# Four GNN layers with residual norms: layers 2 and 3 and the edge weights of layer 4 in one program, on rows normalised edge by edge

### What is the reference?

```python
def _layernorm(x, axis=-1, eps=1e-05):
    m = jnp.mean(x, axis=axis, keepdims=True)
    v = jnp.var(x, axis=axis, keepdims=True)
    return (x - m) / jnp.sqrt(v + eps)

# layer 2 (L1_gnn): norm = rsqrt(degree + 1)
x1 = x * norm[:, None]
agg = segment_sum(x1[col], row) + x1
x = _layernorm(x + (norm[:, None] * agg @ W.T))
# layer 3 (L2_gnn)
x = _layernorm(x + (segment_sum(x[src], dst) @ W.T + b))
# layer 4 (L3_gnn), 4 heads of 32
ft = (x @ W.T).reshape(N, H, D)
a = einsum('ehd,ehd->eh', ft[src], ft[dst]) / sqrt(D)
sa = softmax of a over the edges with the same dst
x = _layernorm(x + (segment_sum(ft[src] * sa, dst) + x))
```

### What was edited?

Layer 2's sums and norm, layer 3's sums and norm and the edge weights become one program, `convolutions`, without barriers between them; window buffers and chunk buffers no longer share memory. Layer 3's source rows are gathered from layer 2's table before its normalisation (`u1`), right behind layer 2's scatter, and normalised at the edge: a square and a root on ScalarE, a reduction, a reciprocal and a multiplication on VectorE for each window. The edge weights gather both ends from layer 3's table before its normalisation (`x2`); bias, squares and reductions are done for each group of 512 edges, first for the source ends and then for the destination ends, and both reciprocal roots go into the logits and weights. The node's own epsilon comes through a table in HBM that is written at the start of the first layer's sums (a store of 12544 pieces of 8 numbers), and gathered by 196 indirect DMAs of one number a row during the first layer's output pass.

```diff
+    eps_table = nc.dram_tensor("eps_table", (NPAD, 1), FP32, kind="Internal").ap()
...
         with nc.sbuf_tensor("l1_rows", [P, EDGE_COLS, D], FP32) as l1_rows:
             base_pass(nc, locals(), x1n_t, u1_t, l1_rows)
-            sum_and_norm(nc, locals(), "l1", u1_all, lambda m: chunked(x2_t)[m, :, :], W1cT, 1, l1_rows, None,
-                         eps_rows=eps_deg)
-        with nc.sbuf_tensor("l2_rows", [P, EDGE_COLS, D], FP32) as l2_rows:
-            sum_and_norm(nc, locals(), "l2", x2_all, lambda m: chunked(x3_t)[m, :, :], W2cT, 0, l2_rows, eps_col,
-                         gather=True, bias=bL2_all)
-        with (nc.sbuf_tensor("l3_rows", [P, EDGE_COLS, D], FP32) as l3_rows,
-              nc.sbuf_tensor("weight", [P, EDGE_COLS, HEADS], FP32) as weight):
-            edge_weights(nc, locals(), x3_all, l3_rows)
-            sum_and_norm(nc, locals(), "l3", x3_all, lambda m: node_rows(out, m, rows_of(m)), half_centre, 0, l3_rows,
-                         eps_quarter, weight=weight)
+            with nc.sbuf_tensor("weight", [P, EDGE_COLS, HEADS], FP32) as weight:
+                convolutions(nc, locals(), l1_rows)
+                sum_and_norm(nc, locals(), "l3", x3_all, lambda m: node_rows(out, m, rows_of(m)), half_centre, 0, l1_rows,
+                             eps_quarter, weight=weight)
...
         @block.scalar
         def _(act):
+            with nc.allow_non_contiguous_dma(reason="one number a node"):
+                act.dma_start(g["eps_table"].rearrange("(m p j) o -> p m (j o)", p=P, j=J),
+                              g["eps_deg"][:, :].rearrange("p (m j) -> p m j", j=J)).then_inc(eps_out, 16)
             act.wait_ge(raw_zero, 1)
...
+        @block.gpsimd
+        def _(pool):
+            for e in range(g["EDGE_COLS"]):
+                c = e % WIN
+                wait(pool, eps_in[c], 16 * (e // WIN))
+                pool.indirect_dma_start(
+                    g["eps_edge"][:, e:e + 1], None, g["eps_table"],
+                    bass.IndirectOffsetOnAxis(ap=g["far_end"][:, 0, e:e + 1], axis=0)).then_inc(eps_in[c], 16)
```

More of the change, by code:

```diff
@@ L1451, in first_layer_out @@
         z_in = [sc.sem(f"z_in{l}") for l in range(LOADS)]
+        eps_in = [sc.sem(f"eps_in{c}") for c in range(WIN)]
         r_ready, turned = sc.sem("r_ready"), sc.sem("turned")
@@ L1465, in _ @@
             nn.load_and_store(sp, CHUNKS, load, lambda m: g["at"](outv, m))
+        @block.gpsimd
[6 more added lines that the diff above has]
+                    bass.IndirectOffsetOnAxis(ap=g["far_end"][:, 0, e:e + 1], axis=0)).then_inc(eps_in[c], 16)
+            for c in range(WIN):
+                pool.wait_ge(eps_in[c], 16 * g["WINDOWS"])
         @block.scalar
@@ L1626, in sum_and_norm @@
     CUT = 5
[L1627 to L1660, removed]
@@ new lines, in load, with store @@
+    def load(self, sp, m, sums):
+        l = m % self.SLOTS
+        wait(sp, self.stored[l], 16 * (m // self.SLOTS))
+        turns = sp.value_load(self.g["sort_need"][0:1, sums.side, m:m + 1], min_val=16, max_val=16 * sums.turns)
+        for c in range(WIN):
+            sp.wait_ge(sums.added[c], turns)
+        sp.dma_start(self.tb[l], self.view[m, :, :]).then_inc(self.t_in[l], 16)
+    def store(self, sp, m):
+        l = m % self.SLOTS
+        sp.wait_ge(self.y_dve, m + 1)
+        sp.wait_ge(self.y_act, m + 1)
+        to = self.result(m)
+        sp.dma_start(to, self.tb[l][0:to.shape[0], :]).then_inc(self.stored[l], 16)
@@ new lines, in all_stored, with on_act, square, root @@
+    def all_stored(self, eng):
+        for l in range(self.SLOTS):
+            eng.wait_ge(self.stored[l], 16 * len(range(l, self.g["CHUNKS"], self.SLOTS)))
+    def on_act(self, act):
+        nc = self.nc
+        def square(m):
+            if self.bias is not None:
+                act.wait_ge(self.u_ready, m + 1)
+            else:
+                act.wait_ge(self.t_in[m % self.SLOTS], 16 * (m // self.SLOTS + 1))
+            wait(act, self.raw_ready if self.eps_rows is not None else self.total_ready, m - 1)
+            nc.scalar.activation(self.sq[m % 2], self.tb[m % self.SLOTS], ACT.Square).then_inc(self.sq_ready, 1)
+        def root(m):
+            l = m % self.SLOTS
+            act.wait_ge(self.total_ready, m + 1)
+            wait(act, self.rstd_ready, m - self.SLOTS + 1)
+            if self.eps_rows is None:
+                root = nc.scalar.activation(self.std[l][:, :], self.total[l][:, :], ACT.Sqrt, bias=self.eps_at[:, 0:1],
+                                            scale=1.0 / D)
+            else:
+                root = nc.scalar.activation(self.std[l][:, :], self.total[l][:, :], ACT.Sqrt, scale=1.0 / D)
+            root.then_inc(self.std_ready, 1)
+        def apply(m):
+            l = m % self.SLOTS
+            act.wait_ge(self.rstd_ready, m + 1)
+            for j in range(self.CUT, J):
+                last = nc.scalar.mul(self.tb[l][:, j * D:(j + 1) * D], self.tb[l][:, j * D:(j + 1) * D],
+                                     self.rstd[l][:, j:j + 1])
+            last.then_inc(self.y_act, 1)
+        chunks = self.g["CHUNKS"]
+        square(0)
+        for m in range(chunks):
+            if m + 1 < chunks:
+                square(m + 1)
+            root(m)
+            if m:
+                apply(m - 1)
+        apply(chunks - 1)
@@ L1662, in by_row, with on_dve, shift, measure @@
+    def on_dve(self, dve):
+        nc, SLOTS, CUT = self.nc, self.SLOTS, self.CUT
         def by_row(flat_tile):
             return flat_tile.rearrange("p (j f) -> p j f", f=D)
+        def shift(m):
+            l = m % SLOTS
+            dve.wait_ge(self.t_in[l], 16 * (m // SLOTS + 1))
+            nc.vector.tensor_tensor(by_row(self.tb[l]), by_row(self.tb[l]),
+                                    self.bias[:, :].unsqueeze(1).to_broadcast([P, J, D]), ALU.add
+                                    ).then_inc(self.u_ready, 1)
+        def measure(m):
+            l = m % SLOTS
+            dve.wait_ge(self.sq_ready, m + 1)
+            wait(dve, self.std_ready, m - SLOTS + 1)
+            if self.eps_rows is None:
+                nc.vector.tensor_reduce(self.total[l][:, :], by_row(self.sq[m % 2]), AXX, ALU.add
+                                        ).then_inc(self.total_ready, 1)
+            else:
+                wait(dve, self.total_ready, m - 1)
+                nc.vector.tensor_reduce(self.raw_total[m % 2][:, :], by_row(self.sq[m % 2]), AXX, ALU.add
+                                        ).then_inc(self.raw_ready, 1)
+                dve.wait_ge(self.raw_ready, m + 1)
+                nc.vector.tensor_tensor(self.total[l][:, :], self.raw_total[m % 2][:, :],
+                                        self.eps_rows[:, m * J:(m + 1) * J], ALU.add).then_inc(self.total_ready, 1)
+        def scale(m):
+            l = m % SLOTS
+            dve.wait_ge(self.std_ready, m + 1)
+            wait(dve, self.y_act, m - SLOTS + 1)
+            nc.vector.reciprocal(self.rstd[l][:, :], self.std[l][:, :]).then_inc(self.rstd_ready, 1)
+            dve.wait_ge(self.rstd_ready, m + 1)
+            body = by_row(self.tb[l])[:, 0:CUT, :]
+            nc.vector.tensor_tensor(body, body, self.rstd[l][:, 0:CUT].unsqueeze(2).to_broadcast([P, CUT, D]),
+                                    ALU.mult).then_inc(self.y_dve, 1)
+        chunks = self.g["CHUNKS"]
+        if self.bias is not None:
+            shift(0)
+        for m in range(chunks):
+            if self.bias is not None and m + 1 < chunks:
+                shift(m + 1)
+            measure(m)
+            if m:
+                scale(m - 1)
+        scale(chunks - 1)
@@ L1665, in _, with sum_and_norm @@
+def sum_and_norm(nc, g, tag, table, result, WT, side, rows, eps_at, weight):
+    CHUNKS = g["CHUNKS"]
+    with Scope(nc, "sum_" + tag) as sc:
+        arena = sc.sb("arena", [P, max(EdgeSums.ROOM, ChunkNorm.ROOM)])
+        psum = sc.ps("psum", [P, 6, 512])
+        sums = EdgeSums(nc, g, sc, "s", table, WT, side, rows, arena, [psum[:, b, :] for b in range(6)])
+        norm = ChunkNorm(nc, g, sc, "n", table, result, arena, eps_at)
+        block = sc.block()
         @block.sync
         def _(sp):
[L1667 to L1679, removed]
-            for m in range(CHUNKS):
[L1681 to L1692, removed]
+            for w in range(sums.windows):
+                sums.load_keys(sp, w)
+            sp.wait_ge(sums.sums_ready, sums.windows)
+            for m in range(CHUNKS):
+                norm.load(sp, m, sums)
+                if m >= norm.LAG:
+                    norm.store(sp, m - norm.LAG)
+            for m in range(CHUNKS - norm.LAG, CHUNKS):
+                norm.store(sp, m)
@@ L1694, in _ @@
+            norm.all_stored(sp)
         @block.gpsimd
         def _(pool):
[L1696 to L1710, removed]
-                wait(pool, added[c], 16 * (e // WIN))
-                pool.indirect_dma_start(table, bass.IndirectOffsetOnAxis(ap=own[:, side, e:e + 1], axis=0),
```

(147 more changed lines are left out.)

400 lines of the change are left out of this document (207 added, 193 removed).

### What did one profiled run look like?

One profiled execution on the slowest core, in us unless ns is written; L12 is line 12 of the kernel. 1 busy time (PEld: TensorE's weight loads), 2 busy tenths in 40 slices (PEclk: granted clock), 3 DMA queues, 4 the chain that ended last, 5 costly groups with the idle time before them and its releaser, 6 DMA issues. The chain is left out here.

```text
span 4786.3 us, 52042 instructions
## 1 busy us (share of the span) xinstructions
PE 2911.3 (61%) x14066; PEld 2015.0 (42%) x14066; DVE 2650.3 (55%) x5889; ACT 2030.0 (42%) x4005; POOL 2736.0 (57%) x2281
## 2 busy tenths in 40 slices
PE   7976788899999944449999400990000444559500
PEld 4545788544444433339965200550000444435300
DVE  4559955433333388878853577331699211154567
ACT  4540000255555488883322566221466111112467
POOL 7726666455555500017768850778883777738860
PEclk9887989899999955559999755995555566679755
DMA  9973468533333299889966899334999122225799
GB/s 345 403 309 60 78 175 237 184 133 139 134 136 136 97 355 332 329 306 399 401 190 90 230 361 353 103 100 61 241 350 318 52 53 53 53 45 90 190 362 393
DMA packets 419487, 1002.50 MB, mean 209 GB/s; under 512 B 71180, under 2 KB 180294, under 8 KB 419226
## 3 DMA queue, kind: packets, MB, share of 16 engines
q1 hardware_dynamic: 233138, 779.50, 44.1%
q0 software_dynamic: 170912, 167.33, 18.5%
q10 hardware_dynamic: 15176, 52.71, 2.8%
HBM read 585.87 MB, written 413.42 MB: 209 GB/s over the span
## 5 line engine op out<-in xcount | busy, mean ns | idle before, releaser
L1712 POOL DMA_INDIRECT x<-l_rows,sort_own x392 | 654.4, 1669 | 191.5 <-issue 113.4
L1727 PE MATMUL sum_l_p_T<-sum_l_arena,l_rows 128*128 128x512 f32 (+3 forms) x1176 | 371.2, 456 | 331.0 <-DVE sum_l_arena L1825 323.5
L1563 POOL DMA_INDIRECT l_rows<-x1n,far_end x196 | 223.4, 1140 | 531.8 <-POOLq L262 472.4
L1783 ACT ACTIVATE sum_l_arena<-sum_l_arena 128x1024 f32<-128x1024 f32 x294 | 310.4, 1056 | 402.8 <-DVE sum_l_arena L1835 233.2
L1727 PEld LDWEIGHTS sum_l_p_T<-sum_l_arena,l_rows 128*128 128x128 f32 x1176 | 211.1, 193 | 571.2 <-DVE sum_l_arena L1825 324.1
L767 POOL DMA_INDIRECT h<-l_rows,l_oi x196 | 344.9, 1760 | 181.4 <-DMA h<-l_rows,l_oi 77.5
L1227 ACT ACTIVATE mlp_act<-mlp_p_z,t,a 128x512 f32<-128x512 f32 x392 | 283.3, 773 | 229.7 <-PE mlp_p_z L1267 229.7
L1267 PE MATMUL mlp_p_z<-mlp_hT,W1T 128*128 128x512 f32 x784 | 370.4, 595 | 1.6 <-DVE mlp_hT L1179 1.6
L1825 DVE TENSOR_SCALAR sum_l_arena<-sum_l_arena,sort_key 128x512 f32<-128x512 f32 (+1 forms) x588 | 198.1, 399 | 310.2 <-PE sum_l_p_T L1738 287.6
L1276 PE MATMUL mlp_p_z<-mlp_act,W2T 128*128 128x512 f32 x784 | 368.9, 593 | 0.0
L1712 POOL DMA_INDIRECT u<-l_rows,sort_own x196 | 315.5, 1610 | 92.3 <-issue 56.1
(11 more groups left out here) (324 smaller groups left out, 7439.3 us busy)
## 6 DMA issues: line engine op xcount, KB each, us to landing
x<-sum_l_arena SPq DMA_DIRECT2D x196, 512.0 KB, 7.7
sum_l_arena<-x SPq DMA_DIRECT2D x196, 512.0 KB, 6.6
h<-prep_xb ACTq DMA_DIRECT2D x98, 512.0 KB, 7.5
l_arena<-h SPq DMA_DIRECT2D x98, 512.0 KB, 6.0
mlp_hb<-h SPq DMA_DIRECT2D x98, 512.0 KB, 3.7
z_t<-mlp_z POOLq DMA_DIRECT2D x98, 512.0 KB, 3.0
out_zb<-z_t SPq DMA_DIRECT2D x98, 512.0 KB, 6.7
x1n<-out_y SPq DMA_DIRECT2D x98, 512.0 KB, 5.3
```

The source lines that it names most:

```text
L1563: pool.indirect_dma_start(rows[:, e, :], None, table, bass.IndirectOffsetOnAxis(ap=g["far_end"][:, 1, e:e + 1], axis=0)).then_inc(arrived[ ...
L1712: pool.indirect_dma_start(table, bass.IndirectOffsetOnAxis(ap=own[:, side, e:e + 1], axis=0), rows[:, e, :], None, compute_op=ALU.add).the ...
L1727: last = nc.tensor.matmul(p_T[s][:, n * P:CSPAN], rows[:, e, :], same[s][:, at_block[n]:at_block[n + 1]], start=(n == 0), stop=(w == 0 and ...
L1783: nc.scalar.activation(sq[m % 2], tb[m % SLOTS], ACT.Square).then_inc(sq_ready, 1)
```

### How long did it take before?

| what | value |
| --- | --- |
| the profiled execution's own time | 4788.0 us |
| its span | 4786.3 us |
| TensorE busy | 61% |
| VectorE busy | 55% |
| ScalarE busy | 42% |
| GpSimd busy (issuing indirect DMAs) | 57% |
| mean granted TensorE clock | 0.77 of 2.4 GHz |

### What was predicted before the run?

Layer 3's windows were taken to be bound by a loop through the engines' orders, then the pass by VectorE: 100 us lost. Smaller terms of +20, +30, -25 and -10 made the sum +115: 4905 us, range 4825 to 5000.

### Did it help?

The edit cost 1.3% of the run time.

The changed kernel took 4847.86 us (median of four runs, 4844.68 to 4855.85) beside 4784.75 us for the kernel before (median of four). The ratio is 1.0133, with a 95% interval of 1.0111 to 1.0154: 63 us slower. The profiled execution's span is 4843.0 us, against 4786.3 us. TensorE's mean granted clock over the span is 0.77 in both, VectorE is busy 58% after 55%, GpSimd 60% after 57%.

What follows compares the result with a forecast made beforehand.

Steps and rivals of the forecast that it cites:

- The sum for layer 3: Layer 3: 49 windows at 10.3 us, 505 us, then the normalising pass, 314 us; together 820 against 720, 100 lost.
- The guess of a lower clock in part: Layer 3's windows: TensorE busy barely half, so a lower granted clock in part; 10.3 us a window, against 9.1 at full clock.
- the 0.5 us for handoffs: Layer 3's window loop: 0.5 us for handoffs, counted in the 9.1 us a window at full clock.
- the gain of the early gather: Layer 3: gather moves beneath layer 2's pass, scatter and windows overlap, so 375 us leave the path.
- The small terms: Outside layer 3's sum: row reads +20, epsilon table +30, edge weights -25, barriers and early loads -10 us.
- 25,000 row reads beside layer 2's pass: Layer 2's normalising pass: the row reads running beside it add 20 us.
- the epsilon table and its 196 gathers: The node's own epsilon, through a table and 196 gathers, adds 30 us.
- barriers and early loads: Fewer barriers and early loads save 10 us.
- -25 in the edge weights: Edge weights: 32 of 392 gathers run ahead at 1.25 us each, 40 us gained, less 15 for flags and waits.

### Why was the prediction right?

Forecast were 4905 us and a slower kernel (4825 to 5000); measured were 4847.86 us, 1.0133 of the kernel before (1.0111 to 1.0154). Direction and cause held; the size of the loss was 115 us in the forecast and 63 us on the chip.

**The main cause is the place of the normalisation at the edge in the order of ScalarE and VectorE.** A window's square stands on ScalarE behind the copies of an earlier window. These wait for that window's projection, which TensorE makes only behind the products of the window between them. Those products wait for VectorE's multiplication and comparisons, and these stand on VectorE behind the reduction of the later window, which waits for its square. Each piece is done once a round and none overlaps another: 10.0 us a window instead of 5.0, 491.8 us for 49 windows instead of 253.1. With the same instructions one window further ahead the kernel took 4627.3 us, 221 us less, with windows of 4.8 us; with the normalisation left out altogether it took 4626.4 us. So neither the amount of work nor the DMAs, which are the same in the faster kernel, hold the windows; the order does.

**The sum for layer 3 held, in part by luck.** The forecast added up the pieces of this chain and had 9.1 us a window at full clock and 10.3 with a lower clock, 505 us for 49 and 820 for the layer; the trace shows 491.8 and 815.3 us, against 722.0 before. The durations taken for pieces that the old kernel did not have were close: the square 0.63 us (0.6 forecast), the reduction and sum 0.85 (0.8), the multiplication 0.69 (0.65). The guess of a lower clock in part was right too: the granted clock was 0.74 in 3000 to 3180 us, against 1.00 before, with TensorE idle 3.6 us of each round, and the products took 4.35 instead of 2.42 us. Ten products more a window, read by nothing, kept the clock at 1.00 and gave back 85 us (4763.0 us). So of the 221 us that the closed loop costs, some 85 go through the clock. Two errors of the sum cancelled. The lower clock cost 1.9 us in the products of a round (4.35 less 2.42) where the forecast had 1.2, and the rest of the round took 8.4 us (10.37 less 1.93; 8.3 us a window in the kernel with the ten added products) where it had 9.1, mostly because the 0.5 us for handoffs is not there: each piece starts within 0.1 us of the end of the last.

The Trainium skill, "TensorE: Matmul & The Clock Gate", Part 1, says that the throttled clock is the default and activity releases it, and that the gate was seen at half and at full rate only, 1.2 and 2.4 GHz, never between; by that rule, 0.74 is a mean of both levels, and the trace agrees in so far as the projection, which comes last in the busy stretch, took 1.16 us as at full clock, and the products after the idle stretch were slow.

**Why the gain of the early gather did not show.** The forecast let the scatter fall off the path and the slow windows take its place. That is what happened: with the gather put back behind layer 2's pass the kernel took 4853.4 us, ratio 1.0145 (1.0123 to 1.0167), which is no difference. With the gather late and the normalisation one window further ahead it took 4741.8 us, against 4627.3 us with the gather early: the early gather is worth 115 us, and only when the windows are not the limit. The changed kernel with the normalisation further ahead, which opens the loop, is 158 us faster than the one before (ratio 0.9665).

**The small terms were off in sum, and they make up most of the miss.** Forecast were +20 us for 25,000 row reads beside layer 2's pass, +30 for the epsilon table and its 196 gathers, -10 for barriers and early loads, -25 in the edge weights: +15 together. Measured in the two traces were -13.3 us up to layer 3's first window, -21.9 in the edge weights and -1.2 behind them: -36.4, which is 51 of the 58 us between the forecast 115 and the traces' 56.7. The term that failed is the epsilon table: it was put at 30 us and cost nothing that the traces show. The first layer's output pass goes on as fast with the 4-byte gathers beside it. The kernel before and then the changed one, over the same 400 us of that pass:

```profile
1700.00:2100.00 400.00, 172.84 (x704) 137.66 (x702) 346.76 (x1664) 361.48 (x791) 0.00 (x0) 0.50 0.94 345
```
```profile
1700.00:2100.00 400.00, 172.05 (x701) 137.18 (x701) 348.52 (x1665) 361.73 (x790) 164.75 (x175) 0.50 0.93 346
```

TensorE made 701 instructions against 704, with 175 gathers on a GpSimd that was idle before. The store of the epsilon table at the start of the first layer's sums did not delay the stages behind it either: the last products of the layer's matrix multiplications, ahead of the output pass, began at 1655.2 us, against 1660.0 before.

The other terms came out near their sizes. The row reads beside layer 2's pass cost 15.6 us (20 forecast): the pass took 296.4 us with them and 280.8 us with the gather behind it; with the normalisation further ahead in both, it was 295.1 and 279.0 us. Missing barriers and early loads gave 10.6 us (10 forecast): the gap between layer 2's last product and its pass, whose buffers no longer share memory with the windows, fell from 5.2 to 0.5 us, and the gap between that pass and layer 3's first window, where a barrier stood, from 10.5 to 4.6 us. In the edge weights 33 gathers ran ahead (32 forecast), and 21.9 us were gained (25 forecast). What nobody forecast is that layer 2's windows began 8.7 us earlier than before, and that its pass without the row reads took 280.8 us instead of 289.9. The cause of these two was not separated. Part of the 8.7 is variation between executions: the first layer's last products began between 1650.7 and 1657.1 us in the traces of the changed kernel and of five edits of its later stages.

### What carries over to other kernels?

Before putting work into a software-pipelined loop, write down for each engine which window's result it handles at each place in its order, and follow the waits round once: if the sum of the chain is longer than the busiest engine's share, move the new work one turn further ahead (here 221 us gained by a few reordered lines, with no buffer more). Price a hidden transfer by what limits the stage behind it: the early gather was worth nothing measurable behind a slow loop and 115 us behind a fast one.

### What was not expected of the hardware?

- 196 indirect gathers of 4 bytes a row took GpSimd as long as gathers of 512 bytes (944 ns median for both), and beside a pass with busy transfers they landed as late (5.7 us in the median; 5.5 us for the row gathers beside layer 2's pass). The Trainium skill, "DMA: Bandwidth & Descriptors", Specifications, lists 512 bytes as the least piece for full rate; the trace agrees in so far as a 128th of the bytes took as long to land.
- The two kinds of gather cost the pass beside them differently. The 4-byte gathers did not slow the first layer's output pass (DMA share 0.94 without them, 0.93 with them). The 512-byte gathers slowed layer 2's pass by 15.6 us, with a DMA share of 1.01 to 1.02 in both cases. Why the first cost nothing was not tested.
- Work that nobody reads made the kernel faster: 480 products in TensorE's idle stretches brought back 85 us, since the clock of the products behind it stayed at 1.00 (2.42 us instead of 4.35).
